# Moving the scaling of the attention output from GpSimd to VectorE, and one maximum tile to another phase

### What does this kernel compute?

```python
def _L1_attn_ref(x, W_Q, W_K, W_V, W_O, b_Q, b_K, b_V, b_O):
    q = jnp.einsum('bsm,hmd->bshd', x, W_Q) + b_Q
    k = jnp.einsum('bsm,hmd->bshd', x, W_K) + b_K
    v = jnp.einsum('bsm,hmd->bshd', x, W_V) + b_V
    scores = jnp.einsum('bqhd,bkhd->bhqk', q, k) / jnp.sqrt(jnp.float32(64))
    scores = jnp.where(causal, scores, -inf)
    pattern = jax.nn.softmax(scores, axis=-1)
    z = jnp.einsum('bhqk,bkhd->bqhd', pattern, v)
    return jnp.einsum('bqhd,hdm->bqm', z, W_O) + b_O
```

### What does the change do?

The multiply `z = z * inv` is no longer done by GpSimd at the start of the phase after next, but by VectorE directly behind the reciprocal that it needs, in the place of the `total` unit. VectorE no longer waits for the multiply of the group before ahead of a reciprocal; it waits for its own reciprocal and for the copy of `z`. Besides, in the list of maxima the second phase of a head pair (lap 1) takes 5 tiles in place of 4, and the ninth (lap 8) 5 in place of 6. The first five phases (34 tiles) and the last five (none) keep their numbers.

```diff
-        MAXIMA = [6, 6, 6, 8, 8] + [(3, 4, 2, 5, 5, 2, 5, 5, 6, 3)[k % LAPS] for k in range(5, GROUPS - 5)] + [0] * 5
-        PLACES = {0: (0, 0, 0, 0, 0), 4: (1, 1, 1, 1, 0), 2: (1, 0, 1, 0, 0), 3: (1, 1, 0, 1, 0), 5: (1, 1, 1, 1, 1),
+        MAXIMA = [6, 6, 6, 8, 8] + [(3, 5, 2, 5, 5, 2, 5, 5, 5, 3)[k % LAPS] for k in range(5, GROUPS - 5)] + [0] * 5
+        PLACES = {0: (0, 0, 0, 0, 0), 2: (1, 0, 1, 0, 0), 3: (1, 1, 0, 1, 0), 5: (1, 1, 1, 1, 1),
                   6: (1, 1, 1, 1, 2), 8: (1, 2, 2, 2, 1)}
...
-            def scale(g):
-                wait_freed(pool, ("total", g, None))
-                pool.wait_ge(z_copied, g + 1)
-                nc.gpsimd.tensor_tensor(z[:, g % 2, :], z[:, g % 2, :], inv[:, :], ALU.mult).then_inc(scaled, 1)
-
             for s, (hp, qc, kt) in enumerate(STEP):
-                if s % PER == 0 and s // PER - 2 in ENDS:
-                    scale(ENDS.index(s // PER - 2))
                 g = hp * NC + qc
...
-            def invert(g):
+            def scale(g):
                 unit = ("total", g, None)
-                if g:
-
-                    dve.wait_ge(scaled, g)
                 wait_filled(dve, unit)
                 free(nc.vector.reciprocal(inv[:, :], banks_of(unit)[0]), unit, 0)
+                wait_freed(dve, unit)
+                dve.wait_ge(z_copied, g + 1)
+                nc.vector.tensor_tensor(z[:, g % 2, :], z[:, g % 2, :], inv[:, :], ALU.mult).then_inc(scaled, 1)
...
                 elif kind == "total":
-                    invert(hp)
+                    scale(hp)
```

### What did one profiled run look like?

The page is one execution under the profiler, slowest core; times in us unless marked ns, Lnnn a source line. Parts: engine busy times, 40 slices in busy tenths (PEclk is TensorE's granted clock), DMA queues, the critical chain, the costliest instruction groups (busy, mean ns, idle before and its releaser), DMA issues. The chain is left out here.

```text
span 1352.6 us, 26661 instructions
## 1 busy us (share of the span) xinstructions
PE 1287.4 (95%) x9860; PEld 677.2 (50%) x9860; DVE 978.1 (72%) x1755; ACT 791.8 (59%) x1423; POOL 732.7 (54%) x560
## 2 busy tenths in 40 slices
PE   6878999999999999989999999999999999999998
PEld 3753222222222237655556656566665655655554
DVE  7666888888887876776766576766666666667767
ACT  5485777877887776544445545455454444554543
POOL 4201070100100113567988888988788888788881
PEclk9798999999999999999999999999999999999998
DMA  1432220000000000000000000000000000000000
GB/s 37 159 120 80 99 69 1 1 1 1 2 1 1 2 1 1 1 1 1 1 0 2 1 1 1 1 1 1 1 1 1 1 1 1 1 1 1 1 17 16
DMA packets 18171, 21.56 MB, mean 16 GB/s; under 512 B 7784, under 2 KB 15872, under 8 KB 16512
## 3 DMA queue, kind: packets, MB, share of 16 engines
q1 hardware_dynamic: 18048, 19.88, 4.6%
HBM read 14.63 MB, written 5.24 MB: 15 GB/s over the span
## 5 line engine op out<-in xcount | busy, mean ns | idle before, releaser
L1592 POOL TENSOR_TENSOR acc<-acc,prob 128x1024 f32<-128x1024 f32 (+3 forms) x250 | 493.2, 1973 | 51.5 <-ACT prob L1914 15.1
L2045 DVE TENSOR_REDUCE part_max<-psum 128x1 f32<-128x512 f32 (+3 forms) x640 | 351.9, 603 | 151.5 <-PE psum L1629 84.2
L1914 ACT ACTIVATE prob<-psum 128x1024 f32<-128x1024 f32 (+3 forms) x268 | 236.9, 897 | 258.9 <-PE psum L1695 225.8
L695 DVE TENSOR_SCALAR w<-psum 128x512 f32<-128x512 f32 x472 | 304.4, 685 | 59.6 <-PE psum L544 46.3
L644 ACT ACTIVATE w<-psum 128x512 f32<-128x512 f32 x552 | 293.9, 600 | 81.8 <-PE psum L544 81.4
L1714 PE MATMUL psum<-prob,v_both 128*64 128x512 f32 (+3 forms) x1280 | 250.2, 532 | 0.6 <-POOL prob L1553 0.6
L564 PE MATMUL psum<-w,v_cols 128*32 128x512 f32 x1536 | 204.1, 604 | 0.0
L1714 PEld LDWEIGHTS psum<-prob,v_both 128*64 128x64 f32 x1280 | 87.6, 137 | 147.4 <-issue 135.3
L1692 PE MATMUL psum<-q_rows,k_lo 64*128 64x512 f32 (+3 forms) x640 | 122.5, 363 | 0.0
L1695 PE MATMUL psum<-max_rows,ones_r 64*128 64x512 f32 (+3 forms) x640 | 121.9, 361 | 0.0
L544 PEld LDWEIGHTS psum<-q_rows,k_rows 32*128 32x128 f32 x768 | 40.1, 181 | 154.0 <-ACT w L644 148.2
(11 more groups left out here) (325 smaller groups left out, 1763.2 us busy)
## 6 DMA issues: line engine op xcount, KB each, us to landing
q_rows<-q_dram SPq DMA_DIRECT2D x12, 256.0 KB
k_rows<-k_dram SPq DMA_DIRECT2D x3, 1024.0 KB
x<-in_L_attn_x SPq DMA_DIRECT2D x4, 256.0 KB, 4.2
mask<-in_L_ffn_attention_mask SPq DMA_DIRECT2D x1, 1024.0 KB, 5.9
q_dram<-x_high SPq DMA_DIRECT2D x1, 1024.0 KB, 6.9
q_dram<-x_low SPq DMA_DIRECT2D x1, 1024.0 KB, 7.1
k_dram<-q_rows SPq DMA_DIRECT2D x1, 1024.0 KB, 9.2
k_dram<-k_rows SPq DMA_DIRECT2D x1, 1024.0 KB, 6.2
```

The source lines that it names most:

```text
L695: nc.vector.tensor_scalar(w[:, s % WR, 2 * m + 1, :], pair_bank[n % RING][1], 0.0, None, ALU.max)\
L1592: nc.gpsimd.tensor_tensor(sums, sums, prob[:, s % PR, :, q0:C], ALU.add).then_inc(summed, 1)
L1914: last = nc.scalar.activation(prob[:, s % PR, :, q0:C], sh.psum[:, first:first + 2, q0:C], ACT.Exp, scale=SCALE)
L2045: free(nc.vector.tensor_reduce(part_max[:, m, i, c:c + 1], src[m][:, 0:cols], AX_X, ALU.max), unit, m)
```

### How long did it take before?

| | us |
|---|---|
| median of 3 runs | 1352.81 |
| lowest and highest | 1352.49, 1354.52 |
| the profiled execution, its own time | 1354.52 |
| its span in the profile | 1352.6 |
| TensorE busy | 1287.4 (95%) |
| VectorE busy | 978.1 (72%) |
| ScalarE busy | 791.8 (59%) |
| GpSimd busy | 732.7 (54%) |

### Did it help?

Run time went up by 1.4%.

| | before | after |
|---|---|---|
| median, us | 1353.25 (1352.49 to 1354.52, 4 runs) | 1371.94 (1370.56 to 1372.12, 4 runs) |
| ratio after to before | | 1.0135, 95% interval 1.0117 to 1.0152 |
| span of the profiled execution, us | 1352.6 | 1370.8 |
| TensorE busy, us | 1287.4 | 1290.7 |
| VectorE busy, us | 978.1 | 1013.3 |

A forecast was written before the change was run, and what follows sets the result against it. The prediction took TensorE to bound the kernel where the change acts, so only its idle time counts. It summed 1352.8 - 1.3 + 19 to about 1370 us, range 1352 to 1388, with slower at 0.70.

The forecast's parts named there:

- TensorE bounds this stage, and only its idle time counts: From 800 to 900 us TensorE is busy 98.14 us of 100; a change is worth what it alters in TensorE's idle time.
- In the phase behind a pair's last chunk all of the multiply becomes idle time: In the phase of the cited rows, where TensorE already idles 0.41 us, all of about 1.6 us becomes TensorE idle time.
- Elsewhere part of it fits into slack: In the other phases 0.5 to 1 us of each multiply fits into slack; in phases with two maxima, all of it.
- The multiply takes longer beside GpSimd: On SBUF data a VectorE multiply takes 0.69 us with GpSimd quiet, 2.41 beside its adds; estimated mean about 1.6 us.
- Mean loss of 0.6 us a multiply, 19 us: Over all 31 multiplies added on VectorE, a mean loss of 0.6 us each: 31 x 0.6 = 19 us.
- 1.3 us back near the end: From about 1300 us GpSimd's summing holds up TensorE; one multiply less in that group's sums gains about 1.3 us.
- the way to the other side: Multiplies mostly take 0.69 us and fit slack; GpSimd frees probabilities earlier, ScalarE and TensorE idle less: about 1349 us; faster 0.15.
- The moved maximum as nothing: One maximum more in a head pair's second phase, one less in its ninth, counted as nothing in the sum.

### Why was the prediction right: the added multiply holds up the reduces that TensorE waits for?

The main cause of the 18.7 us (1353.25 to 1371.94 us): VectorE now does 31 more instructions between a reciprocal and the maximum reduces, 37.0 us in all, and the reduces free the PSUM banks that TensorE needs for its next score units. With the multiply alone moved and the maxima list left as it was, the kernel took 1372.75 us; with only the list changed, 1354.60 us. Two shorter forms of the added multiply are used below. In the one, the reciprocal is written back to its PSUM bank and the multiply reads it there ("PSUM operand"); in the other, the multiply is cut from 512 to 8 columns. "Behind a last chunk" is the place where the reciprocal for a head pair's fourth chunk of queries falls, at the end of the next pair's first phase; it comes seven times between 663 us and the end.

- **TensorE bounds this stage, and only its idle time counts.** Right. TensorE's busy time changed by 3 us, its idle time from 600 to 1300 us by 12.4 us, while GpSimd worked 38 us less and VectorE 35 us more.
- **In the phase behind a pair's last chunk all of the multiply becomes idle time.** Right. Near 868 us, every 0.1 us by which the reduce started later was 0.1 us of TensorE idle time: the reduce began 3.27, 3.70, 4.23 and 4.71 us after the reciprocal's start with the multiply on GpSimd, with 8 columns and a PSUM operand, with 512 columns and a PSUM operand, and as changed, and TensorE idled 0.23, 0.66, 1.18 and 1.66 us. A reason that fits: the phase before this place is the diagonal one, with narrow tiles, and its 16 value matmuls take 2.32 us, less than the 3.36 us of the reciprocal, so that TensorE is back at the ring of banks before VectorE is free. Behind the other chunks they take 3.60 us.
- **Elsewhere part of it fits into slack.** Right, and sharper than it was put: a multiply of 0.69 us fits in whole. With a PSUM operand the stretch from 663 us to the last reciprocal (28 multiplies) grew by 6.44 us against the multiply on GpSimd, and the seven intervals behind a last chunk alone grew by 6.62 us, so the other 21 multiplies of the stretch cost nothing. As changed, those seven intervals grew by 8.92 us and the whole stretch by 16.15. The other 7.23 us came from places where the same multiply without contention was free: behind a third chunk it took 1.8 us and cost 0.7 in six of seven places, behind a second 1.3 us and cost 0.35, behind a first, where the next phase has two maxima, 0.69 us and cost 0.06. Of the 8.92 us about 1.1, as an estimate, aren't the multiply's length: the last of the seven intervals grew by 2.57 us, the three others with a long multiply by 1.41 to 1.43. In it the granted clock of TensorE was 0.50 of full from 1284 to 1287 us, its lower level (1.2 of 2.4 GHz), and shortly before TensorE had idled 1.71 us. The row has busy us of PE, PEld, DVE, ACT and POOL, then the clock:

```profile
1285.00:1286.00 1.00, 1.00 (x7) 0.80 (x7) 0.79 (x2) 0.00 (x0) 1.00 (x1) 0.50 0.00 0
```

- **The multiply takes longer beside GpSimd.** Right in kind, too long in size. 1.6 us was the estimate, 1.19 us was measured (0.69 to 1.85). With the reciprocal kept in PSUM, so that only one input comes from SBUF, each took 0.69 us and the kernel 1361.89 us: at least 10 of the 18.7 us were waiting beside GpSimd. How it waits can be seen in the changed kernel's timeline:

```profile
829.30 4.89 POOL L1585 TENSOR_TENSOR acc<-acc,prob 128x1024 f32<-128x1024 f32 x2
...
832.91 1.83 DVE L2054 TENSOR_TENSOR z<-z,inv 128x512 f32<-128x512 f32 x1
```

GpSimd's second add ends at 834.19 us and the multiply at 834.74, 0.55 us later, less than the 0.69 us that it takes alone. With 8 columns it is plainer still: the multiply has 0.17 us of work when GpSimd is idle, but here it ends only with GpSimd's add (830.07 and 830.04 us):

```profile
825.18 4.86 POOL L1585 TENSOR_TENSOR acc<-acc,prob 128x1024 f32<-128x1024 f32 x2
...
828.80 1.27 DVE L2054 TENSOR_TENSOR z<-z,inv 128x8 f32<-128x8 f32 x1
```

The Trainium skill, page "SBUF — State Buffer", section "Who interferes with whom", says that a VectorE instruction with two SBUF inputs contends with a GpSimd instruction that reads SBUF. It calls the port pair that the two share an exclusive lock, and says that the order of issue decides who blocks. The traces agree: the multiply that started second ended with or behind the add, and each of the 31 with one PSUM input took 0.69 us.

- **Mean loss of 0.6 us a multiply, 19 us.** Right in sum: 16.15 us over the 28 multiplies of that stretch, 0.58 us each. Inside it the multiply was shorter than estimated (1.19 for 1.6 us), and less of it fitted into slack (0.61 for 1.0 us). The two misses of 0.4 us cancel, so that the sum came out this close is in part luck.
- **1.3 us back near the end.** Wrong. The forecast was that GpSimd, with one multiply less near the end, would release TensorE earlier. From the third last reciprocal to the second last it took 25.62 us before, 25.58 us with the multiply on VectorE and a PSUM operand, and 25.96 us as changed; before and with the PSUM operand, TensorE waited 1.36 us there for GpSimd's last add. The gap that the multiply left in GpSimd's work is filled by a wait for ScalarE. First the timeline before, then with the PSUM operand, then GpSimd near the end in the latter:

```profile
829.23 1.29 POOL L1559 TENSOR_TENSOR z<-z,inv 128x512 f32<-128x512 f32 x1
829.27 2.19 ACT L1914 ACTIVATE prob<-psum 128x1024 f32<-128x1024 f32 x2 [5.16 <-POOL acc L1592]
...
830.47 2.39 POOL L1592 TENSOR_TENSOR acc<-acc,prob 128x1024 f32<-128x1024 f32 x1
```

```profile
831.89 1.02 ACT L1907 ACTIVATE prob<-psum 128x1024 f32<-128x1024 f32 x1 [5.17 <-POOL acc L1585]
...
833.00 2.39 POOL L1585 TENSOR_TENSOR acc<-acc,prob 128x1024 f32<-128x1024 f32 x1 [1.12 <-ACT prob L1907]
```

```profile
1305.58 9.94 POOL L1585 TENSOR_TENSOR acc<-acc,prob 128x1024 f32<-128x1024 f32 x4 [1.40 <-ACT prob L1907]
```

ScalarE's exponential waits for GpSimd's add to free a `prob` tile, and GpSimd's next add waits for that exponential of 1.02 us. Before, the 1.29 us multiply stood in just that gap; without it GpSimd idles there for 1.12 us, near the end for 1.40 us, so taking it away bought nothing. This fits with the way to the other side not coming (a quiet multiply that fits into slack while GpSimd frees the probabilities earlier, about 1349 us): even the kernel whose multiplies all took 0.69 us needed 1361.89 us.

- **The moved maximum as nothing.** Measured alone, ratio 1.0011 (1.0002 to 1.0020), 1.5 to 1.9 us of loss, a small term that was left out. Beside the moved multiply it isn't seen: 1372.75 us without it, 1371.94 us with it. The parts don't simply add.

What stays open: up to 0.5 us of the kernel with 8 columns and a PSUM operand (5.0 us slower, of which 3.0 are the reduces and 1.5 to 1.9 the maxima list), which is within the spread of its runs (1356.47 to 1359.98 us). Not run was a kernel with the multiply on VectorE but behind the reduces; whether it would take back the loss isn't shown.

### What carries over to other kernels?

Before moving an instruction to a less busy engine, look at what that engine frees right behind the new place and who waits for it: busy shares (VectorE 72%) said that there was room, while the row of one matmul that idled 0.41 us for a reduce said that there was none at that place. Look also whether the old engine will only wait in the hole that the instruction leaves: 31 multiplies of 1.3 us were free on GpSimd. If the work must move, try one operand in PSUM where the other engine is busy in SBUF, which here was worth 10 us of 18.7.

### What did the runs show of the hardware that wasn't expected?

Cutting a VectorE multiply with two SBUF inputs from 512 to 8 columns took its mean only from 1.19 to 0.67 us, since most of what is left is waiting for GpSimd's running add. A cut-down instruction is no zero-cost stand-in unless the contention is gone too. And making VectorE wait for its own multiply before it frees the bank moved the reduce by another 0.22 us: with a multiply of 0.69 us it started 4.23 us after the reciprocal's start with that wait, and 4.01 us without it. Last, the granted clock of TensorE was 0.50 of full from 1284 to 1287 us in the changed kernel, shortly after an idle time of 1.71 us. That interval grew by about 1.1 us more than the like ones before it.
